# Routing six experts per token from the logits: fewer VectorE steps, two-byte one-hots with the choices innermost, and table matmuls one tile later

## The chip, the cores and the metric

The kernel runs on one core of a Trainium2 chip. A core has five engines that run side by side and wait for each other by semaphores: TensorE (PE, matrix products into PSUM), VectorE (DVE), ScalarE (ACT), GpSimd (POOL) and SyncE (SP), which here only starts transfers. The metric is the device time of one execution in microseconds. The median of three runs is 452.68 us (452.54 to 453.35).

## The reference, cut to what matters

Sixteen sequences of 128 tokens, each of 256 features, pass a cross-attention with long convolutions. After that, each token is normalised and goes through a mixture of 64 experts of which it uses six, besides a shared network:

```python
logits = xf @ gate_w.T                       # 2048 tokens x 64 experts
scores = jax.nn.softmax(logits, axis=-1)
gate_vals, idx = jax.lax.top_k(scores, 6)
fe = idx.reshape(-1)
onehot = (fe[:, None] == jnp.arange(64)[None, :]).astype(jnp.int32)
pos = take_along_axis(jnp.cumsum(onehot, axis=0) - 1, fe[:, None], axis=1)[:, 0]
keep = pos < 128                             # each expert has 128 places
buf = full((64, 128), N).at[fe, pos].set(token, mode='drop')
xe = xpad[buf]                               # the rows of each expert's tokens
...                                          # two products, silu, one product for each expert
routed = (op * gate_vals[:, None]).reshape(N, 6, D).sum(axis=1)
z = silu(xf @ sw1.T) * (xf @ sw3.T) @ sw2.T  # the shared network
return routed + z
```

The kernel's routing thus has to find for every token its six experts and their softmax weights, to count for every choice how many earlier choices went to the same expert (its rank), and to fill a table that tells for each expert and each rank the token's number.

## The kernel before, in words

Tokens are handled in 16 tiles of 128 (one token to a partition), four tiles to a group. The attention runs over four groups of 16 heads. For each head GpSimd makes products of keys and values (line 381), TensorE convolves them (lines 1007 to 1009, three accumulations into one of three PSUM banks), VectorE multiplies by the queries (line 531) and VectorE (line 543) or GpSimd (lines 397 to 402, seven of 16 heads) sums over one index. TensorE may start the convolution of head h + 2 when VectorE has done with head h - 1. At a group's end TensorE transposes the result (line 1025), VectorE adds it to the tokens (line 552) and takes their statistics (line 562), GpSimd makes the scales (lines 421 and 423) and ScalarE normalises a tile (line 852).

The routing of the tiles of one group is spread over the heads of the next, by hand: a step has a tick, tile t starts four heads after tile t - 1, and a step of tick k is done k heads after its tile's start. VectorE's table STEPS gives the tick and the place within a head (0 ahead of the product by the queries, 1 behind it, 2 behind the sum). TensorE has a list of its own, done two convolutions ahead of VectorE. In ticks: transposes of a tile (1, line 1036), router matmuls (2, line 1046, into PSUM region LOGIT), largest logit (3, line 580) and its negative (3, line 586), on ScalarE the exponential with its sum (line 863), on VectorE the reciprocal, the scores, the eight largest scores (5, lines 590 to 600), their indices and the copy of the six gates (6, lines 605 and 606), the cast of the indices into the row (6, line 610) and the one-hot of the six chosen experts (6, line 617); rank matmuls on TensorE (7, line 1066), multiplication of the one-hot by the ranks (7, line 626), the six ranks as a sum (8, line 633) and a one-hot of the ranks, 6 x 128 (8, line 639). ScalarE multiplies the expert one-hot by two parts of the token's number, the lane and the tile (line 904). At tick 9 TensorE adds the tile's counts to the ranks (line 1053) and puts the numbers into the table (line 1057).

Each engine handles its list strictly in order. The heads end with tile 9 on its way (LEFT is 9). The rest of the routing then runs in a written-out loop, beside six blocks of the shared network: per block TensorE has two matmuls for G and two for U (line 1079, each in two passes), ScalarE four steps on 512 columns (lines 877 to 882), GpSimd two products (lines 412 and 415). When the last tile is in the table, VectorE turns it into row numbers (lines 797 to 805) and GpSimd fetches the experts' rows (line 465). Then the experts run, one after the other.

Of the kernel before, what the change touches and what calls it, by code (L numbers as in the profile page):

```python
# [17 lines left out]
BF16 = mybir.dt.bfloat16  # L18
I32 = mybir.dt.int32
U32 = mybir.dt.uint32  # L20
# [40 lines left out]
def build(nc, x, ctxT, taps, dskip, gateT, wa, wb, sw13, sw2, out):  # L61
# [4 lines left out]
    with stack:  # L66
# [3 lines left out]
        def sem(name):  # L70
# [5 lines left out]
        tri = sb("tri", [P, P], BF16)  # L76
        upto = sb("upto", [P, P], BF16)
        iota_e = sb("iota_e", [P, E])
        iota_r = sb("iota_r", [P, CAP])
        lane1 = sb("lane1", [P, 1])  # L80
        tile_no = sb("tile_no", [P, B])
# [32 lines left out]
        top = sb("top", [P, 8])  # L114
        negm = sb("negm", [P, 1])
        ex = sb("ex", [P, E])
        silu_table = sb("silu_table", [1, 1])
        exsum = sb("exsum", [P, 1])
        rsum = sb("rsum", [P, 1])
        score = sb("score", [P, E])  # L120
        top8 = sb("top8", [P, 8])
        idx8 = sb("idx8", [P, 8], U32)
        onehot = sb("onehot", [P, 2, TOPK, E], BF16)
        rank = sb("rank", [P, TOPK, E])
        rank6 = sb("rank6", [P, TOPK])
        rank_hot = sb("rank_hot", [P, TOPK, CAP], BF16)
        token_hot = sb("token_hot", [P, TOPK, 2, E], BF16)
        tabf = sb("tabf", [P, E])
# [33 lines left out]
        TABLE = bank[7][:, 0:2 * E]  # L162
# [25 lines left out]
        xf_tr, xfT_ready, logit_done, negm_ready, ex_ready, router_step = [sem(n) for n in (  # L188
            "xf_transposed", "xfT_ready", "logit_done", "negm_ready", "ex_ready", "router_step")]
        top_done, rank_done, rank_used, rank6_ready, rank_hot_ready, hot_ready, table_done, table_step = [sem(n) for n in (  # L190
            "top_done", "rank_done", "rank_used", "rank6_ready", "rank_hot_ready", "token_hot_ready", "table_done", "table_step")]
# [15 lines left out]

        R_STEPS = 6
# [62 lines left out]
        def _(sp):  # L271
# [35 lines left out]
            with sp.Fori(0, GROUPS) as g:  # L307
                for j in range(GB):
                    t = GB * g + j
                    sp.wait_ge(xf_ready, t + 1)  # L310
                    sp.wait_ge(router_step, R_STEPS * t + R_STEPS)
                    sp.dma_start(xf_dram[bass.ds(t * P, P), :], rows[:, j, :]).then_inc(stored[j], 16)
# [27 lines left out]
        def _(pool):  # L340
# [20 lines left out]
            for to, step, base, lane in ((iota_r, 1, 0, 0), (lane1, 0, 1, 1), (tile_no, 1, 0, 0),  # L361
                                         (spare, 0, TOKENS + 1, 1)):
                pool.iota(to[:, :], pattern=[[step, to.shape[1]]], base=base, channel_multiplier=lane,
# [910 lines left out]
```

## Time and profile before

| what | value |
|---|---|
| median of three runs | 452.68 us |
| the profiled execution, whole | 455.02 us |
| its span in the profile | 453.3 us |
| VectorE busy | 273.7 us (60%) |
| TensorE matmuls busy | 347.7 us (77%) |
| GpSimd busy | 304.9 us (67%) |
| ScalarE busy | 126.1 us (28%) |

The profile is of one execution. Its span runs from the first to the last instruction; 1.7 us of the execution lie around it. It has three parts: attention, with routing from 64 us on, up to 158 us; the rest of the routing with the first blocks of the shared network, up to 207 us; and the experts. Matmuls overlap, so that six of them take less than six times their mean. TensorE has two clock levels, 1.2 and 2.4 GHz; PEclk is the mean granted clock as a share of the higher.

### The profile page before, as it was taken

To read this page: it belongs to the slowest core of one execution; us is meant where nothing else is said; L and a number is where in the kernel's file an instruction comes from. 1 tells how busy PE (TensorE), PEld (TensorE's weight loads), DVE (VectorE), ACT (ScalarE), POOL (GpSimd) and SP (SyncE) were. 2 spreads that over 40 slices of the span, in tenths; PEclk is the share of its full clock that TensorE was granted. 3 is DMA by queue.
4 is the path that set the end of the run, shared out by engine and by line. 5 is a ranking of instruction groups with operands and counts; after the bars stand their busy time and mean duration, and the time that the engine had idled before them with its cause. 6 is when DMAs were issued, how large, how long until landed. Compare 5 with 4: busy or idle time off the path is not lost.

```text
span 453.3 us, 6725 instructions
## 1 busy us (share of the span) xinstructions
PE 347.7 (77%) x1792; PEld 264.5 (58%) x1792; DVE 273.7 (60%) x889; ACT 126.1 (28%) x345; POOL 304.9 (67%) x380
## 2 busy tenths in 40 slices
PE   1878687586666379973999999999999999999100
PEld 0767586475565255532786776787666677876100
DVE  5999989989999986992333433343323234433144
ACT  2143012122222326761232333323223323233000
POOL 7599698887387113575577777777777878887510
PEclk9989989889969868996999999999999999999755
DMA  8999910000000000001599999998999987555579
GB/s 281 391 386 362 355 60 12 12 16 13 27 12 14 13 25 14 27 25 49 140 234 238 259 256 251 252 241 226 254 231 251 242 235 168 81 87 72 72 212 341
DMA packets 42324, 72.94 MB, mean 161 GB/s; under 512 B 4912, under 2 KB 31024, under 8 KB 42160
## 3 DMA queue, kind: packets, MB, share of 16 engines
q1 hardware_dynamic: 30000, 55.21, 36.4%
q0 software_dynamic: 12288, 17.31, 21.7%
q8 instruction: 15, 0.25, 0.2%
q14 instruction: 21, 0.17, 0.1%
HBM read 55.19 MB, written 17.31 MB: 160 GB/s over the span
## 4 chain that ended last, share of the span: by engine, by line
PE 40%; DVE 19%; DMA 16%; POOL 12%; issue 11%; ACT 1%; SPq 1%; DVEq 0%; POOLq 0%; ACTq 0%
DMA routed_sum<-prod,slot_token 11%; PE bank L1186 11%; POOL kv L381 5%; PE bank L1079 5%; DVE prod L531 5%; PE bank L1097 4%; PE bank L1205 4%; PE bank L1207 4%; DVE o L543 3%; PE bank L1171 2%; DMA qT<-token_rows,slot_token 2%; POOL prod L397 2%; DVE rank_hot L639 2%; PE bank L1007 2%; POOL routed_sum L478 2%
## 5 line engine op out<-in xcount | busy, mean ns | idle before, releaser
L478 POOL DMA_INDIRECT routed_sum<-prod,slot_token x64 | 101.4, 1585 | 36.8 <-issue 11.2
L1186 PE MATMUL bank<-w_sb,xn 128*128 128x352 f32 x256 | 87.9, 467 | 0.3 <-ACT xn L948 0.3
L465 POOL DMA_INDIRECT qT<-token_rows,slot_token x64 | 67.9, 1060 | 22.9 <-issue 15.8
L381 POOL TENSOR_TENSOR kv<-kT 128x256 f32<-128x256 f32 (+1 forms) x128 | 61.8, 512 | 11.0 <-PE bank L1009 11.0
L1007 PE MATMUL bank<-kv,T 128*128 128x192 f32 x128 | 38.5, 385 | 38.7 <-DVE prod L531 22.4
L1186 PEld LDWEIGHTS bank<-w_sb,xn 128*128 128x128 f32 x256 | 49.4, 194 | 28.8 <-issue 13.2
L781 DVE TENSOR_SCALAR prod<-bank,gate 128x256 f32<-128x256 f32 x64 | 30.9, 483 | 56.5 <-PE bank L1207 32.5
L770 DVE TENSOR_TENSOR he<-ge,bank 128x176 f32<-128x176 f32 x64 | 21.6, 337 | 71.4 <-ACT ge L956 71.4
L956 ACT ACTIVATE ge<-bank 128x176 f32<-128x176 f32 x64 | 20.3, 318 | 132.8 <-PE bank L1186 132.8
L531 DVE TENSOR_TENSOR prod<-bank,qT 128x128 f32<-128x128 f32 (+1 forms) x192 | 51.0, 320 | 3.0 <-POOL o L402 1.8
L1079 PE MATMUL bank<-kT,sw_sb 128*128 128x512 f32 (+1 forms) x96 | 49.7, 621 | 0.9 <-ACT prod L878 0.5
L1007 PEld LDWEIGHTS bank<-kv,T 128*128 128x128 f32 x128 | 22.3, 210 | 46.2 <-POOL kv L381 27.7
L543 DVE TENSOR_REDUCE o<-prod 128x64 f32<-128x512 f32 x39 | 41.6, 1069 | 0.0
L1205 PE MATMUL bank<-w_sb,xn 128*128 128x256 f32 x128 | 38.4, 382 | 2.1 <-issue 1.5
L1207 PE MATMUL bank<-wb_sb,xn 128*128 128x256 f32 x128 | 38.1, 379 | 0.0
L1008 PE MATMUL bank<-kv,T 128*128 128x192 f32 x128 | 34.5, 354 | 0.0
L397 POOL TENSOR_TENSOR prod<-prod 128x256 f32<-128x256 f32 x25 | 22.6, 906 | 17.3 <-PE bank L1025 12.1
L1009 PE MATMUL bank<-kv,T 128*128 128x192 f32 x128 | 34.1, 351 | 0.0
L1171 PEld LDWEIGHTS bank<-ident,qT 128*128 128x128 f32 x128 | 17.2, 143 | 28.5 <-issue 12.4
L1171 PE MATMUL bank<-ident,qT 128*128 128x128 f32 x128 | 25.5, 282 | 9.2 <-DMA qT<-token_rows,slot_token 8.5
L948 ACT ACTIVATE xn<-bank 128x256 f32<-128x256 f32 x64 | 24.6, 384 | 11.6 <-PE bank L1171 11.3
L1207 PEld LDWEIGHTS bank<-wb_sb,xn 128*128 128x128 f32 x128 | 24.3, 190 | 3.3
(117 smaller groups left out, 588.8 us busy)
## 6 DMA issues: line engine op xcount, KB each, us to landing
w_sb<-in_wa SPq DMA_DIRECT2D x64, 480.0 KB, 5.1
routed_sum<-blank SPq DMA_DIRECT2D x2, 2176.0 KB, 19.5
wb_sb<-in_wb SPq DMA_DIRECT2D x64, 48.0 KB, 5.0
token_rows<-rows SPq DMA_DIRECT2D x16, 136.0 KB, 1.7
T<-in_taps SPq DMA_DIRECT2D x4, 512.0 KB, 7.1
T<-routed_sum SPq DMA_DIRECT2D x4, 512.0 KB, 5.4
kT<-routed_sum SPq DMA_DIRECT2D x4, 512.0 KB, 5.6
out<-kT SPq DMA_DIRECT2D x4, 512.0 KB, 4.2
```

Of the source, the lines that this page charges most:

```text
L381: last = pool.tensor_tensor(kv[:, h % KVR, :, part].rearrange("p a (i j) -> p a i j", i=HH2), ki.unsqueeze(3).to_broadcast([P, LB * GB, HH ...
L465: pool.indirect_dma_start(out=xe[:, s, :], out_offset=None, in_=xf_dram, in_offset=bass.IndirectOffsetOnAxis(ap=slot_token[:, e:e + 1], ax ...
L478: pool.indirect_dma_start(out=acc_dram[i], out_offset=bass.IndirectOffsetOnAxis(ap=slot_token[:, e:e + 1], axis=0), in_=ye[:, j % YE_R, :] ...
L531: last = dve.tensor_tensor(prod[:, h % PR, :, i * HD:(i + HH2) * HD].rearrange("p a (i j) -> p a i j", j=HD)[:, :, :, j], yij, qh[:, :, i: ...
L543: dve.tensor_reduce(o[:, :, h * HD:(h + 1) * HD], prod[:, h % PR, :, :].rearrange("p a (i j) -> p a j i", j=HD), AX.X, ALU.add).then_inc(r ...
L1007: pe.matmul(y[:, 0:half], lhsT=T[:, h, 0:P], rhs=kv0, start=True, stop=True)
L1008: pe.matmul(y[:, half:2 * half], lhsT=T[:, h, P:2 * P], rhs=kv0, start=True, stop=False)
L1079: last = pe.matmul(out[0:rows_of, :], lhsT=sw13_sb[:, k, col + m * P:col + m * P + rows_of], rhs=kT[:, g, k * GB:(k + 1) * GB, :].rearrang ...
L1171: last = pe.transpose(XT[:, k * P:(k + 1) * P], xe[:, s, k * P:(k + 1) * P], ident[:, :])
L1186: last = pe.matmul(HH[j % 2][:, 0:2 * FI], lhsT=xeT[:, j % 2, k, :], rhs=w_sb[:, r, k * 2 * FI:(k + 1) * 2 * FI], start=k == 0, stop=k == 1)
L1205: pe.matmul(YE[:, 0:L], lhsT=heT[:, j % 2, 0, :], rhs=w_sb[:, r, 4 * FI:WA], start=True, stop=False)
L1207: pe.matmul(YE[:, 0:L], lhsT=heT[:, j % 2, 1, :], rhs=wb_sb[:, r, :], start=False, stop=True).then_inc(e_down, 1)
```

## The change

The six experts are taken from the logits and no longer from the scores: one search for the eight largest logits and one for their indices, which go into the row as integers, without a copy and a cast. ScalarE negates the largest logit, takes the exponential of all logits for the sum and, in one more step, of the six largest; VectorE has only the reciprocal and one multiplication of six elements left. The one-hots, the counting table and the ranks are fp16. In the one-hot of the ranks the six choices are the innermost index, so that all operands of that comparison are contiguous. The token's number is one fp16 number (up to 2048), so that ScalarE makes one product and the table has 64 columns and no longer 128. The table matmuls of tile t - 1 now follow the counts of tile t. Several small buffers are doubled. The ticks change:

```diff
             def largest(t, j):
                 dve.wait_ge(logit_done, t + 1)
...
+                dve.max(top[:, t % 2, :], LOGIT).then_inc(top_done, 1)
+
+            def best_experts(t, j):
                 dve.wait_ge(top_done, t + 1)
...
+                dve.max_index(rows[:, j, EXP:EXP + 8].bitcast(U32), top[:, t % 2, :], LOGIT).then_inc(index_done, 1)
+
+            def gates_of(t, j):
                 dve.wait_ge(ex_ready, t + 1)
...
+                dve.reciprocal(rsum[:, :], exsum[:, t % 2, :]).then_inc(rsum_ready, 1)
+                dve.wait_ge(rsum_ready, t + 1)
+                dve.tensor_scalar(rows[:, j, GATE:GATE + TOPK], ex6[:, t % 2, :], rsum[:, 0:1], None, ALU.mult
+                                  ).then_inc(gates_out, 1)
...
             def choose(t, j):
-                dve.wait_ge(router_step, t * R_STEPS + 6)
+                dve.wait_ge(index_done, t + 1)
...
             def rank_onehot(t, j):
                 dve.wait_ge(rank6_ready, t + 1)
-                if later(t):
-                    dve.wait_ge(table_done, t)
-                dve.tensor_tensor(rank_hot[:, :, :], iota_r[:, :].unsqueeze(1).to_broadcast([P, TOPK, CAP]),
-                                  rank6[:, :].unsqueeze(2).to_broadcast([P, TOPK, CAP]), ALU.is_equal
+                if later(t, 2):
+                    dve.wait_ge(table_done, t - 1)
+                dve.tensor_tensor(rank_hot[:, t % 2, :, :], iota_rk[:, :, :],
+                                  rank6[:, :].unsqueeze(1).to_broadcast([P, CAP, TOPK]), ALU.is_equal
                                   ).then_inc(rank_hot_ready, 1)
...
-            STEPS = ((3, 1, largest), (7, 1, rank_of_choice), (3, 2, negative),
-                     (5, 0, one_over), (5, 1, scores), (5, 2, best), (6, 0, best_experts), (6, 1, experts_out),
-                     (6, 2, choose), (8, 0, ranks), (8, 2, rank_onehot),)
+            STEPS = ((3, 1, largest), (3, 2, best_experts), (4, 0, choose), (4, 1, gates_of), (5, 1, rank_of_choice),
+                     (6, 0, ranks), (6, 1, rank_onehot),)
...
             def softmax(t):
+                act.wait_ge(index_done, t + 1)
+                act.activation(negm[:, :], top[:, t % 2, 0:1], ACT.Copy, scale=-1.0).then_inc(negm_ready, 1)
                 act.wait_ge(negm_ready, t + 1)
...
+                act.activation(ex[:, :], LOGIT, ACT.Exp, bias=negm[:, 0:1], scale=1.0, accum_out=exsum[:, t % 2, :])
+                act.activation(ex6[:, t % 2, :], top[:, t % 2, 0:TOPK], ACT.Exp, bias=negm[:, 0:1], scale=1.0
+                               ).then_inc(ex_ready, 1)
...
             def stage_table(t, j):
+                pe.wait_ge(hot_ready, t + 1)
+                pe.wait_ge(rank_hot_ready, t + 1)
+                for k in range(TOPK):
+                    last = pe.matmul(TABLE, lhsT=rank_hot[:, t % 2, :, k], rhs=token_hot[:, t % 2, k, :],
+                                     start=False, stop=k == TOPK - 1, skip_group_check=True)
+                last.then_inc(table_done, 1)
+
+            def stage_count(t, j):
                 pe.wait_ge(rank_used, t + 1)
...
+                last.then_inc(counted, 1)
+                if later(t):
+                    stage_table(t - 1, (t - 1) % GB)
...
-                for ticks, stage in ((1, stage_xf), (9, stage_table), (2, stage_router), (7, stage_rank)):
+                for ticks, stage in ((1, stage_xf), (7, stage_count), (2, stage_router), (5, stage_rank)):
```

The line numbers of the changed kernel are smaller by 3 to 18 in the engines' parts: line 531 becomes 528, 543 becomes 540, 617 becomes 599, 626 becomes 608, 639 becomes 622, and on TensorE 1007 becomes 983, 1036 becomes 1012, 1046 becomes 1022, 1066 becomes 1048, 1079 becomes 1061; the counts stand in line 1038 and the table matmuls in line 1030.

VectorE in the middle of a group, from the copy of one tile's gates (top) through the one-hot of its choices (onehot) to the multiplication by its ranks (rank); prod is the product by the queries. Before:

```order
L606 COPY rows<-top 128x6
L531 TENSOR_TENSOR prod<-bank,qT 128x8x32
L531 TENSOR_TENSOR prod<-bank,qT 128x8x4x4 x2
L610 CAST rows<-idx 128x6
L617 TENSOR_TENSOR onehot<-iota_e,rows 128x384
L531 TENSOR_TENSOR prod<-bank,qT 128x8x32
L531 TENSOR_TENSOR prod<-bank,qT 128x8x4x4 x2
L580 MAX top<-bank 128x8
L626 TENSOR_TENSOR rank<-onehot,bank 128x384
```

And with the change, from the largest logits of a tile to the multiplication by its ranks:

```order
L577 MAX top<-bank 128x8
L540 TENSOR_REDUCE o<-prod 128x8x8
L584 MAX_INDEX rows<-top,bank 128x8
L599 TENSOR_TENSOR onehot<-iota_e,rows 128x384
L528 TENSOR_TENSOR prod<-bank,qT 128x8x32
L528 TENSOR_TENSOR prod<-bank,qT 128x8x4x4 x2
L588 RECIPROCAL rsum<-exsum 128x1
L590 TENSOR_SCALAR rows<-ex,rsum 128x6
L528 TENSOR_TENSOR prod<-bank,qT 128x8x32
L528 TENSOR_TENSOR prod<-bank,qT 128x8x4x4 x2
L608 TENSOR_TENSOR rank<-onehot,bank 128x384
```

The one-hot moved from behind a cast to directly behind the index search of its tile, and two products and the gates, not one product and the next tile's maximum, stand between it and the multiplication.

TensorE in the middle of a group, four heads from the transposes of one tile (ident, rows) on; three matmuls with kv and T are a convolution, tri gives the ranks, upto the counts, rank_hot the table. Before:

```order
L1036 MATMUL bank<-ident,rows 128x128 x2
L1053 MATMUL bank<-onehot,upto 128x64 x6
L1057 MATMUL bank<-token_hot,rank_hot 128x128 x6
L1007 MATMUL bank<-kv,T 128x192
L1008 MATMUL bank<-kv,T 128x192
L1009 MATMUL bank<-kv,T 128x192
L1046 MATMUL bank<-gw,kT 128x64 x2
L1007 MATMUL bank<-kv,T 128x192
L1008 MATMUL bank<-kv,T 128x192
L1009 MATMUL bank<-kv,T 128x192
L1066 MATMUL bank<-onehot,tri 128x64 x6
```

And with the change:

```order
L1012 MATMUL bank<-ident,rows 128x128 x2
L1048 MATMUL bank<-onehot,tri 128x64 x6
L983 MATMUL bank<-kv,T 128x192
L984 MATMUL bank<-kv,T 128x192
L985 MATMUL bank<-kv,T 128x192
L1022 MATMUL bank<-gw,kT 128x64 x2
L983 MATMUL bank<-kv,T 128x192
L984 MATMUL bank<-kv,T 128x192
L985 MATMUL bank<-kv,T 128x192
L1038 MATMUL bank<-onehot,upto 128x64 x6
L1030 MATMUL bank<-token_hot,rank_hot 128x64 x6
```

The rank matmuls and the counts with the table have changed places: the ranks now stand right behind the next tile's transposes.

TensorE behind the heads, one tile and one block of the shared network (kT, sw_sb). Before:

```order
L1046 MATMUL bank<-gw,kT 128x64 x2
L1079 MATMUL bank<-kT,sw_sb 128x512 x2
L1053 MATMUL bank<-onehot,upto 128x64 x6
L1057 MATMUL bank<-token_hot,rank_hot 128x128 x6
L1036 MATMUL bank<-ident,rows 128x128 x2
L1079 MATMUL bank<-kT,sw_sb 128x512 x2
L1066 MATMUL bank<-onehot,tri 128x64 x6
```

And with the change:

```order
L1022 MATMUL bank<-gw,kT 128x64 x2
L1061 MATMUL bank<-kT,sw_sb 128x512 x2
L1012 MATMUL bank<-ident,rows 128x128 x2
L1038 MATMUL bank<-onehot,upto 128x64 x6
L1030 MATMUL bank<-token_hot,rank_hot 128x64 x6
L1048 MATMUL bank<-onehot,tri 128x64 x6
L1061 MATMUL bank<-kT,sw_sb 128x512 x2
```

The rank matmuls of the next tile moved ahead of the block's second half, and the table matmuls in the same place are those of a tile earlier.

## Rows read from the trace of the kernel before

**Rows 1.** Busy time by stretch: us, then each engine with instructions, granted clock, DMA.
```profile
84.00:122.00 38.00, 25.57 (x187) 23.06 (x185) 35.92 (x113) 8.47 (x22) 25.98 (x50) 0.91 0.04 13
166.00:208.00 42.00, 33.95 (x196) 18.14 (x196) 34.02 (x83) 25.99 (x58) 19.10 (x14) 0.91 0.06 21
```

**Rows 2.** Timeline of VectorE, one mid-group tile: start us, us, instruction, [idle before].
```profile
105.00 0.53 DVE L626 TENSOR_TENSOR rank<-onehot,bank 128x384 f32<-128x384 bf16 x1
...
107.69 0.94 DVE L639 TENSOR_TENSOR rank_hot<-iota_r,rank 128x768 bf16<-128x768 f32 x1
...
109.35 0.45 DVE L594 TENSOR_SCALAR score<-ex,rsum 128x64 f32<-128x64 f32 x1
...
110.72 0.21 DVE L600 MAX8 top<-score 128x8 f32<-128x64 f32 x1
...
111.29 0.39 DVE L606 COPY rows<-top 128x6 f32<-128x6 f32 x1
111.59 0.81 DVE L531 TENSOR_TENSOR prod<-bank,qT 128x256 f32<-128x256 f32 x3
112.32 0.15 DVE L610 CAST rows<-idx 128x6 f32<-128x6 uint32 x1
112.51 0.56 DVE L617 TENSOR_TENSOR onehot<-iota_e,rows 128x384 bf16<-128x384 f32 x1
...
113.97 0.55 DVE L626 TENSOR_TENSOR rank<-onehot,bank 128x384 f32<-128x384 bf16 x1
```

**Rows 3.** Timeline of TensorE, at a group's start and in its middle.
```profile
88.21 0.98 PE L1007 MATMUL bank<-kv,T 128*128 128x192 f32 x2 [3.55 <-POOL kv L381]
...
90.26 0.64 PE L1036 MATMUL bank<-ident,rows 128*128 128x128 f32 x2
...
108.97 0.38 PE L1036 MATMUL bank<-ident,rows 128*128 128x128 f32 x2
109.18 0.34 PE L1053 MATMUL bank<-onehot,upto 128*128 128x64 bf16 x6
...
112.54 0.56 PE L1007 MATMUL bank<-kv,T 128*128 128x192 f32 x2 [1.26 <-DVE prod L531]
...
113.59 0.34 PE L1066 MATMUL bank<-onehot,tri 128*128 128x64 bf16 x6
```

**Rows 4.** Timeline of TensorE behind the heads (PEld is a weight load).
```profile
182.09 0.34 PE L1053 MATMUL bank<-onehot,upto 128*128 128x64 bf16 x6
...
185.86 0.19 PEld L1079 LDWEIGHTS bank<-kT,sw_sb 128*128 128x128 f32 x1 [0.24 <-issue]
...
187.15 0.34 PE L1053 MATMUL bank<-onehot,upto 128*128 128x64 bf16 x6
...
188.26 0.49 PE L1057 MATMUL bank<-token_hot,rank_hot 128*128 128x128 bf16 x6 [0.77 <-DVE rank_hot L639]
...
190.71 0.53 PE L1046 MATMUL bank<-gw,kT 128*128 128x64 f32 x3
```

**Rows 5.** Timeline of all engines, from the end of the heads to the first fetch.
```profile
158.22 0.54 DVE L633 TENSOR_REDUCE rank<-rank 128x6 f32<-128x384 f32 x1
...
158.36 1.97 PE L1025 MATMUL bank<-ident,o 128*128 128x128 f32 x8 [1.99 <-DVE o L543]
...
161.71 1.41 DVE L552 TENSOR_TENSOR X<-X,bank 128x256 f32<-128x256 f32 x4
...
165.84 1.09 PE L1046 MATMUL bank<-gw,kT 128*128 128x64 f32 x4 [3.30 <-ACT ex L863]
...
173.83 0.64 PE L1046 MATMUL bank<-gw,kT 128*128 128x64 f32 x4
...
202.34 0.59 ACT L882 ACTIVATE prod<-bank 96x512 f32<-96x512 f32 x1 [1.53 <-PE bank L1079]
...
206.88 0.23 DVE L805 TENSOR_TENSOR slot_token<-tabf,empty 128x64 int32<-128x64 f32 x1
...
208.10 1.27 POOL L465 DMA_INDIRECT qT<-token_rows,slot_token  x1 [3.73 <-DVE slot_token L805]
```

More of the change, by code:

```diff
@@ L602, in best_experts @@
-            def best_experts(t, j):
-                dve.wait_ge(router_step, t * R_STEPS + 3)
-                dve.sem_inc(held, 1)
-                dve.max_index(idx8[:, :], top8[:, :], score[:, :]).then_inc(router_step, 1)
-                dve.tensor_copy(rows[:, j, GATE:GATE + TOPK], top8[:, 0:TOPK]).then_inc(router_step, 1)
-            def experts_out(t, j):
-                dve.wait_ge(router_step, t * R_STEPS + 5)
-                dve.tensor_copy(rows[:, j, EXP:EXP + TOPK], idx8[:, 0:TOPK]).then_inc(router_step, 1)
+                if later(t, GB):
+                    dve.wait_ge(onehot_ready, t - GB + 1)
@@ L632, in ranks @@
                     dve.wait_ge(rank_hot_ready, t)
-                dve.tensor_reduce(rank6[:, :], rank[:, :, :], AX.X, ALU.add).then_inc(rank6_ready, 1)
+                with nc.allow_low_precision(reason="one term of the sum is not zero, an integer below 2048"):
+                    dve.tensor_reduce(rank6[:, :], rank[:, :, :], AX.X, ALU.add).then_inc(rank6_ready, 1)
             def rank_onehot(t, j):
                 dve.wait_ge(rank6_ready, t + 1)
-                if later(t):
-                    dve.wait_ge(table_done, t)
-                dve.tensor_tensor(rank_hot[:, :, :], iota_r[:, :].unsqueeze(1).to_broadcast([P, TOPK, CAP]),
-                                  rank6[:, :].unsqueeze(2).to_broadcast([P, TOPK, CAP]), ALU.is_equal
+                if later(t, 2):
+                    dve.wait_ge(table_done, t - 1)
+                dve.tensor_tensor(rank_hot[:, t % 2, :, :], iota_rk[:, :, :],
+                                  rank6[:, :].unsqueeze(1).to_broadcast([P, CAP, TOPK]), ALU.is_equal
                                   ).then_inc(rank_hot_ready, 1)
@@ L900, in hot @@
                 act.wait_ge(onehot_ready, t + 1)
-                if later(t):
-                    act.wait_ge(table_done, t)
-                for v, of_token in ((0, lane1[:, 0:1]), (1, tile_no[:, t:t + 1])):
-                    act.activation(token_hot[:, :, v, :], onehot[:, t % 2, :, :], ACT.Identity, scale=of_token
-                                   ).then_inc(hot_ready, 1)
+                if later(t, 2):
+                    act.wait_ge(table_done, t - 1)
+                act.activation(token_hot[:, t % 2, :, :], onehot[:, t % 2, :, :], ACT.Identity, scale=token1[:, t:t + 1]
+                               ).then_inc(hot_ready, 1)
             for g in range(GROUPS):
@@ L1157, in _ @@
                         gate_or_up("g", n, k)
-                run((stage_table, u), (stage_xf, u + 3))
+                run((stage_xf, u + 3))
+                if u < B - 1:
+                    run((stage_count, u), (stage_rank, u + 1))
+                else:
+                    pe.wait_ge(rank_used, B)
+                    run((stage_table, u - 1), (stage_table, u))
                 if n < EARLY:
```

127 lines of the change are left out of this document (49 added, 78 removed).

## The prediction, made before the changed kernel ran

> **What bounds the kernel now.** I first read the table of engine busy time by stretch. From 84 to 122 us, where attention and routing run side by side, VectorE is busy 35.92 of 38 us, GpSimd 25.98 and TensorE 25.57 [rows 1]: VectorE sets the pace, and time that it loses or saves moves the end. From 166 to 208 us, the routing of the last tiles beside six blocks of the shared network, TensorE has 33.95 of 42 us and VectorE 34.02 [rows 1]: neither is full, so the order matters. What comes after (the experts) starts with the first fetch of rows at 208.10 [rows 5] and depends on nothing that this change touches, so I carry a shift of that fetch to the end unchanged.
>
> Then I read the timeline, one tile in the middle of a group. From one multiplication of the ranks to the next (105.00 to 113.97) a tile takes 8.97 us, four heads [rows 2]. TensorE's convolution of head h+2 starts 0.95 after VectorE starts its product for head h-1 (111.59 to 112.54), its last output has left 1.05 later, when the rank matmuls begin (113.59), and VectorE takes their result 0.38 after that [rows 2, 3].
>
> **Groups: what VectorE loses.** Per tile the change drops the score (0.45), the second maximum (0.21), the copy (0.39) and the cast (0.15): 1.20 us [rows 2]; the negation goes to ScalarE, which is idle for most of this stretch (8.47 of 38 us) [rows 1]. The rank one-hot of 768 elements takes 0.94 [rows 2]. With all operands two bytes wide and contiguous it has as many bytes as 384 four-byte elements, for which the expert one-hot takes 0.56 [rows 2]. The bounds are 0.94 (nothing gained) and 0.56; I take 0.56, whose byte count it matches: 0.38 saved. That price is shown by no row. The Trainium skill (VectorE: DVE Perf Modes, The perf-mode tier table) gives tensor_tensor double rate for two-byte operands in SBUF and none beyond; by its formula the step would be (384 + 151) / 0.96 GHz = 0.56 us, an estimate, and the sum would not change.
>
> **Groups: what VectorE gets.** The index search now stands right before the one-hot that reads it: a wait of about 0.15 for its end (its own time is not new). Reciprocal and gate scaling stand next to each other and the second waits for the first: about 0.20 (a six-element copy takes 0.15 to 0.39) [rows 2].
>
> The larger item is a new wait. Choosing moves from tick 6 to 4, the multiplication by the ranks from tick 7 to 5, and on TensorE the rank matmuls from the slot of tick 7 to that of tick 5. That slot also holds the transposes of the next tile, which stand ahead of them (0.21, 108.97 to 109.18) [rows 3]. So after the product of head h-1 starts, the ranks are there at 0.95 + 1.05 + 0.21 + 0.38 = 2.6 us. VectorE has between the two only that product, the gates and one more product, 0.72 + 0.28 + 0.72 = 1.7 (0.73 from 111.59 to 112.32) [rows 2]. It waits about 0.88 per tile. The same sum for before gives 2.38 (111.59 to 113.97) against some 2.26 of work, a wait of 0.12. Queued behind the waiting multiplication are the sum of head h-2, the rank sum and the next product, for which TensorE waits in turn. New wait: 0.76.
>
> Per tile: -1.20 - 0.38 + 0.15 + 0.20 + 0.76 = -0.47, so 8.5 in place of 8.97. Seven tiles lie in the middle of a group: -3.3. Two lie at a group's start, where TensorE has stood idle for 3.5 us and comes back at the lower clock: a convolution then takes 2.05 (88.21 to 90.26) [rows 3], and the wait becomes about 2.3; there the gain is gone and I count 0. Against that, the rank sum and rank one-hot of tile 8 now stand before the end of the heads and no longer behind it: +1.0. The heads therefore end about 2.3 us sooner. If the new wait does not arise, it is 0.76 x 9 = 6.8 more; if the one-hot keeps its price, 0.38 x 7 = 2.7 less.
>
> **After the heads.** T is 158.22, where VectorE has finished the last sum; the first fetch is at 208.10, T + 49.9 [rows 5]. Its parts are: to the router matmuls of tile 11, 7.6 (165.84); to those of tile 12, 8.0 (173.83); three more tiles, 16.9 (190.71) [rows 4]; the rest, 17.4.
>
> First part. Before, VectorE does 3.5 us of routing for tiles 8 and 9 ahead of the residual sums (158.22 to 161.71) [rows 5], and the router of tile 11 waits 3.30 for the softmax of tile 10 (165.84) [rows 5], whose negated maximum stands behind the statistics of the last group. Now only the one-hot of tile 9 (0.56) comes first; its rank matmuls stand ahead of the eight transposes (1.97 at the lower clock) [rows 5], so the transposes end at T + 2.9. Router matmuls, maximum and index of tile 10 stand ahead of the statistics: T + 4.3. The softmax now takes three ScalarE steps, about 0.9. The router of tile 11 starts at T + 5.2. Saved 2.4.
>
> Second part. The 8.0 us of before are at the lower clock. TensorE's own work of a tile at full clock is 5.06 (182.09 to 187.15, from one count to the next without an idle gap) [rows 4]. Statistics and normalisation for tile 12 hold the transposes to about T + 8, so 5.8 is the least. I take 6.5, between 5.8 and 8.0: by this walk TensorE idles 1.4 us before this part, not 3.30. Saved 1.5.
>
> Third part. The periods of before average 5.63, since the six table matmuls wait for the rank one-hot of their own tile (0.77 at 188.26) [rows 4]. Now they read a one-hot that is one tile old. VectorE was busy for 34.02 us over some seven tiles [rows 1], 4.9 each, and loses at least the 1.20 and 0.38 of above, so that TensorE's 5.06 becomes the bound. ScalarE, busy 25.99 of 42 us [rows 1], trades one 384-element product for two small steps and stays below. I take 5.2, three times: 15.6. Saved 1.3.
>
> The rest. Two blocks of TensorE work, less the transposes of tiles that no longer come: 9.0. Then ScalarE copies the last block out (0.59, 202.34) [rows 5] and only then multiplies the last one-hot (I take as long again), table matmuls 0.5, two closing steps in place of five (0.23 each, 206.88) [rows 5], and 1.0 until the fetch starts: 12.2 against 17.4. Saved 5.2.
>
> Together T + 39.5: 10.4 saved, with bounds of 7.6 and 11.5 (first period at 8.0, the other periods at 5.63; or 5.8 and 5.06).
>
> **The sum.** 2.3 + 10.4 = 12.7 us. The profiled execution took 455.02 (span 453.3); it would take 442.3. It lies 2.34 above the median of 452.68, and the forecast goes by that median: **440.0**. The set-up (a larger counting table on GpSimd before 5 us, while it waits for VectorE until 6.2 us) and the rows of the experts I count at nothing.
>
> **Rivals.**
> 1. *The rank wait does not arise*, as TensorE gets ahead or keeps its clock: 6.8 more, and up to 1 us in the second part: 432 to 434. For it speaks that neither multiplication of [rows 2] shows an idle time ahead of it; against it stands the sum of 2.6 against 1.7.
> 2. *The new rank one-hot keeps its price* of 0.94: 442.7. VectorE's slack hides it after the heads.
> 3. *The strided weights are slow to load.* The table's stationary operand now has its columns 12 bytes apart. Six two-byte loads with their matmuls now take 0.34 (113.59) [rows 3], one four-byte load 0.19 (185.86) [rows 4]. If each load became as slow as that, a table would cost 6 x 0.13 = 0.8 more: in the groups TensorE's idle time hides it, behind the heads it adds 0.8 to seven tiles, 5.6: 445.6. The Trainium skill speaks for this one (SBUF — State Buffer, Door 1: The DMA port swizzle): reads that go on to a new 16-byte line each time pay a penalty, and at 12 bytes most do. The Trainium skill (TensorE: Matmul & The Clock Gate, Weight-path perf modes) says, the other way, that its fast load takes strided columns too; no row here decides between them.
> 4. *Slower than before: the clock.* With the rank matmuls of each tile awaited by VectorE, each at the lower clock, the wait is 2.3 in place of 0.9 in seven tiles (+9.8), and the periods after the heads are 8.0 in place of 5.2 (four of them, +11.2, and +1.5 in the second part): 462. [...]
> 5. *Nothing changes at the end*, because something behind the fetch sets it: 452.7. The experts begin with an idle TensorE that waits for this fetch, which speaks against it.
>
> **How the numbers follow.** Forecast 0.60 (437 to 443), rival 1 0.14, rival 2 0.10, rival 3 0.10, rival 4 0.04, rival 5 0.02. The range of 433 to 446.5 leaves out half of rival 1, all of 4 and 5, and a little of the rest, under 0.2. Faster by over 0.2% (0.9 us, about what a measurement of this kernel can tell from no change) 0.94, within it 0.02, slower 0.04.
>
> **What would show it.** Right: VectorE idles about 0.9 us ahead of each rank multiplication within the heads, named as waiting for the rank matmuls; the rank one-hot takes 0.56; router matmuls follow each other by 5.1 to 5.3 us behind the heads; the first fetch is near 195.4. Wrong: a rank one-hot of 0.94; six table matmuls of clearly over 0.34; periods above 5.5; a fetch that comes sooner without an end that comes sooner by as much.

## The result, and the profile after

The changed kernel takes 438.65 us (median of four runs, 436.64 to 441.56), the kernel before 453.01 beside it; the ratio is 0.967, 95% interval 0.960 to 0.975. The profiled execution took 439.69, its span 438.0 in place of 453.3. Some executions of a kernel are slower than the rest; medians here and below leave them out, and only the trace of run 7 is of such a one (451.48 us, where its eight others have a median of 449.07).

T is again the point where VectorE has the last attention sum. It moved from 158.22 to 155.51, the first fetch from 208.10 [rows 5] to 193.39. So 2.7 us were gained among the heads and 12.0 between T and the fetch; 0.6 of the 15.3 lie behind it.

Busy time by stretch (columns as in [rows 1]):

```profile
84.00:122.00 38.00, 26.65 (x191) 24.40 (x192) 35.19 (x104) 8.68 (x28) 27.16 (x54) 0.91 0.05 16
157.00:194.00 37.00, 31.61 (x209) 18.44 (x207) 26.20 (x73) 26.50 (x66) 18.27 (x15) 0.96 0.08 28
```

VectorE is still nearly full within the heads. Behind them it is busy for 26 of 37 us, and TensorE for 32.

A tile in the middle of a group, VectorE's timeline (answers to [rows 2]):

```profile
100.79 0.56 DVE L608 TENSOR_TENSOR rank<-onehot,bank 128x384 f32<-128x384 f16 x1 [0.59 <-PE bank L1048]
...
103.44 0.55 DVE L622 TENSOR_TENSOR rank_hot<-iota_rk,rank 128x768 f16<-128x768 f16 x1
...
106.77 0.81 DVE L528 TENSOR_TENSOR prod<-bank,qT 128x256 f32<-128x256 f32 x3
107.50 0.15 DVE L588 RECIPROCAL rsum<-exsum 128x1 f32<-128x1 f32 x1
107.69 0.72 DVE L590 TENSOR_SCALAR rows<-ex,rsum 128x6 f32<-128x6 f32 x1
108.33 0.81 DVE L528 TENSOR_TENSOR prod<-bank,qT 128x256 f32<-128x256 f32 x3
109.37 0.56 DVE L608 TENSOR_TENSOR rank<-onehot,bank 128x384 f32<-128x384 f16 x1 [0.24 <-PE bank L1048]
```

The tile takes 8.58 us (100.79 to 109.37) in place of 8.97. The rank one-hot takes 0.55, not 0.94. The rank multiplication waits for TensorE, which in the middle of a group it did not before (only at the two groups' starts, 0.84 and 0.83), and comes 2.60 after the product at 106.77 starts.

Behind the heads, TensorE's timeline (answers to [rows 4, 5]):

```profile
156.44 1.95 PE L1001 MATMUL bank<-ident,o 128*128 128x128 f32 x8
...
161.03 0.63 PE L1022 MATMUL bank<-gw,kT 128*128 128x64 f32 x4 [1.47 <-ACT ex L840]
...
166.90 0.55 PE L1022 MATMUL bank<-gw,kT 128*128 128x64 f32 x4
...
171.71 0.55 PE L1022 MATMUL bank<-gw,kT 128*128 128x64 f32 x4
...
174.06 0.34 PE L1038 MATMUL bank<-onehot,upto 128*128 128x64 f16 x6
174.24 0.44 PE L1030 MATMUL bank<-token_hot,rank_hot 128*128 128x64 f16 x6
174.51 0.34 PE L1048 MATMUL bank<-onehot,tri 128*128 128x64 f16 x6
...
181.27 0.55 PE L1022 MATMUL bank<-gw,kT 128*128 128x64 f32 x4
```

Router matmuls (line 1022) follow each other by 5.87 and then 4.81, 4.75, 4.81, with no idle time of TensorE in the last three. The table matmuls there waited up to 0.77 before [rows 4]. And the end, all engines:

```profile
189.59 1.64 DVE L622 TENSOR_TENSOR rank_hot<-iota_rk,rank 128x768 f16<-128x768 f16 x1
...
191.37 0.44 PE L1030 MATMUL bank<-token_hot,rank_hot 128*128 128x64 f16 x6 [0.97 <-ACT token_hot L880]
191.85 0.28 DVE L776 TENSOR_SCALAR empty<-bank,spare 128x64 f32<-128x64 f32 x1 [0.62 <-PE bank L1030]
192.17 0.22 DVE L778 SCALAR_TENSOR_TENSOR slot_token<-bank,empty 128x64 int32<-128x64 f32 x1
193.39 1.28 POOL L462 DMA_INDIRECT qT<-token_rows,slot_token  x1 [1.00 <-DVE slot_token L778]
```

### The profile page after: what moved, and what is told of

Read it like the earlier page. It is cut to its first block, busy times and chain, and to the rows that moved or that the text cites. A ratio compares the mean times of both kernels' runs of the same rounds, so it can differ in the third digit from the quotient of the medians.

```text
span 438.0 us, 6628 instructions
## 1 busy us (share of the span) xinstructions
PE 340.5 (78%) x1786; PEld 261.1 (60%) x1786; DVE 256.2 (58%) x822; ACT 124.0 (28%) x361; POOL 303.6 (69%) x379
## 4 chain that ended last, share of the span: by engine, by line
PE 30%; DMA 16%; POOL 11%; issue 11%; DVE 4%; ACT 0%; SPq 0%; DVEq 0%; POOLq 0%
DMA routed_sum<-prod,slot_token 12%; PE bank L1172 8%; PE bank L1061 6%; POOL routed_sum L475 6%; PE bank L1079 3%; PE bank L1191 3%; PE bank L1193 3%; POOL qT L462 3%; DMA qT<-token_rows,slot_token 2%; PE bank L1157 2%; DMA kT<-routed_sum 2%; POOL kv L378 1%; DVE prod L528 1%; PE bank L983 1%; PE bank L1182 1%
## 5 line engine op out<-in xcount | busy, mean ns | idle before, releaser
L378 POOL TENSOR_TENSOR kv<-kT 128x256 f32<-128x256 f32 (+1 forms) x128 | 63.8, 527 | 9.5 <-PE bank L985 9.4
L1061 PE MATMUL bank<-kT,sw_sb 128*128 128x512 f32 (+1 forms) x96 | 47.6, 600 | 0.0
L394 POOL TENSOR_TENSOR prod<-prod 128x256 f32<-128x256 f32 x25 | 19.2, 767 | 16.8 <-DVE prod L528 13.6
```

Source lines behind the costliest of these rows:

```text
L378: last = pool.tensor_tensor(kv[:, h % KVR, :, part].rearrange("p a (i j) -> p a i j", i=HH2), ki.unsqueeze(3).to_broadcast([P, LB * GB, HH ...
L1061: last = pe.matmul(out[0:rows_of, :], lhsT=sw13_sb[:, k, col + m * P:col + m * P + rows_of], rhs=kT[:, g, k * GB:(k + 1) * GB, :].rearrang ...
```

## The experiments

The marks of all kernels, each from its own trace (us). "Periods" is the mean of the three that follow the first; "rest" runs from the last router matmuls to the fetch. The ratio is to the kernel before, with its 95% interval.

| kernel | median | ratio | T | T to router 11 | first period | periods | rest | fetch |
|---|---|---|---|---|---|---|---|---|
| before | 453.0 | 1 | 158.22 | 7.62 | 7.99 | 5.63 | 17.39 | 208.10 |
| changed | 438.65 | 0.967 (0.960-0.975) | 155.51 | 5.52 | 5.87 | 4.79 | 12.12 | 193.39 |
| changed, again | 438.58 | 0.970 (0.963-0.977) | 155.89 | 5.50 | 5.87 | 4.79 | 12.11 | 193.75 |
| 1 four-byte rank one-hot | 441.67 | 0.977 (0.969-0.985) | 160.14 | 5.50 | 6.55 | 4.69 | 11.78 | 198.03 |
| 2 ranks behind a sum | 438.62 | 0.969 (0.963-0.975) | 153.52 | 5.50 | 5.88 | 4.79 | 12.11 | 191.38 |
| 3 gates undivided | 438.89 | 0.971 (0.967-0.976) | 157.18 | 5.51 | 6.55 | 4.79 | 12.11 | 195.73 |
| 4 table of the same tile | 439.62 | 0.970 (0.963-0.976) | 155.34 | 5.51 | 6.76 | 4.79 | 12.79 | 194.77 |
| 5 as 2, gates on ScalarE | 435.33 | 0.962 (0.958-0.966) | 150.79 | 5.52 | 7.87 | 4.79 | 12.12 | 190.67 |
| 6 ranks ahead of transposes | 440.24 | 0.974 (0.970-0.978) | 153.91 | 5.51 | 7.70 | 4.79 | 12.11 | 193.61 |
| 7 padded tiles | 449.07 | 0.991 (0.988-0.995) | 166.39 | 5.52 | 7.20 | 4.79 | 12.88 | 206.36 |
| 8 blocks one tile earlier | 437.19 | 0.964 (0.958-0.970) | 155.83 | 5.50 | 5.88 | 5.05 | 9.80 | 192.15 |
| 9 edits 5, 6 and 8 | 427.80 | 0.946 (0.941-0.951) | 148.76 | 4.50 | 5.70 | 4.79 | 9.63 | 182.96 |
| 10 padded behind the heads | 443.16 | 0.978 (0.973-0.982) | 156.37 | 5.51 | 5.87 | 4.79 | 13.63 | 195.75 |
| 11 the same, table as in 4 | 446.60 | 0.985 (0.980-0.991) | 155.72 | 5.52 | 6.79 | 5.57 | 14.44 | 199.17 |

T is the start of the instruction behind the last attention sum. Executions of neighbouring kernels overlap in time, so the marks decide; each is of one trace. From the fetch to the end of the span the fourteen traces take 239.9 to 245.2 us, the two of the changed kernel alone 244.6 and 241.9, though no run's edit aims at that part: a shift of the fetch by 2 us need not show in a median. The first row that matters is the changed kernel run again:

> The changed kernel once more, unaltered, as the yardstick for the runs beside it. Both theories: about 438 us, last attention sums at 155.5 us, first fetch of the experts at 193.4 us, each within 1 us.

Its marks agree to 0.4 us at T and 0.04 us from there on. Shifts of T below are against 155.7, the mean of the two traces.

### What sets the time among the heads

**1. The rank one-hot with four-byte operands.**

```diff
-        iota_rk = sb("iota_rk", [P, CAP, TOPK], F16)
+        iota_rk = sb("iota_rk", [P, CAP])
-        rank_hot = sb("rank_hot", [P, 2, CAP, TOPK], F16)
+        rank_hot = sb("rank_hot", [P, 2, TOPK, CAP], F16)
...
```

> The rank one-hot alone goes back to four-byte operands with the ranks innermost, so the table matmuls load contiguous weights again. Theory (VectorE's work sets a tile's time among the heads): the one-hot lasts 0.94 us in place of 0.55, the end of the last sums moves from 155.5 to about 159 us (nine tiles by 0.4), and the stretch from there to the first fetch stays at about 38 us, since TensorE sets the periods there; the kernel is 3.6 to 4 us slower. Rival A (the rank path sets a tile's time, and the one-hot lies behind it): the last sums stay within 1 us of 155.5. Rival B (strided weights cost TensorE something): the six table matmuls, 0.27 us from start to start in the changed kernel, get shorter.

T came at 160.14, 4.4 us later: 0.39 in each tile (the middle tiles take 8.98 us, not 8.58) and 0.8 for a wait that the second tile did not have (there the granted clock is 0.63 from 76 to 80 us, 1.00 in the changed kernel). The theory holds, rival A falls. Rival B is right too, in a small size:

```profile
184.10 0.34 PE L1030 MATMUL bank<-token_hot,rank_hot 128*128 128x64 f16 x6
184.28 0.34 PE L1048 MATMUL bank<-onehot,tri 128*128 128x64 f16 x6
```

With contiguous weights the six table matmuls take 0.18 from start to start, against 0.27 (174.24 to 174.51 above), and the periods are shorter by just that 0.10.

**3. Less work ahead of the rank multiplication.**

```diff
-                dve.reciprocal(rsum[:, :], exsum[:, t % 2, :]).then_inc(rsum_ready, 1)
-                dve.wait_ge(rsum_ready, t + 1)
-                dve.tensor_scalar(rows[:, j, GATE:GATE + TOPK], ex6[:, t % 2, :], rsum[:, 0:1], None, ALU.mult
-                                  ).then_inc(gates_out, 1)
+                pass
...
```

> The gates are left undivided: ScalarE writes the exponentials into the row, and VectorE does neither the reciprocal nor the scaling by it, so the weights of the chosen experts, and the output with them, are other numbers; all else is computed as before. It takes 0.6 to 0.8 us of work out of each tile, and all of it stands between the product that TensorE reads and the rank multiplication. Theory (in the tiles with a wait the path over TensorE of 2.6 us sets when the ranks come, and work ahead of them only shortens the wait): the waits grow by what is removed, to 0.9 us or so in a tile in the middle, the last sums end at most 1.5 us sooner. Rival (VectorE's work alone sets a tile's time): 0.64 to 0.83 for each of nine tiles, some 6.5 us sooner.

VectorE's waits from 84 to 157 us (total, times, longest), in the changed kernel:

```profile
DVE rank L608 <- PE bank L1048: 4.6, 6, 1.6
```

and here:

```profile
DVE rank L604 <- PE bank L1042: 9.2, 6, 2.5
```

Each of these waits grew by the work removed (0.24 to 1.06 in a middle tile), and the tile still takes 8.58 us. From the second rank multiplication to T it is 76.6 us here (80.59 to 157.18), 76.7 in the changed kernel (78.79 to 155.51). T is 1.5 later, not sooner: the second tile too now waits 1.47 for ranks, at a lower granted clock (0.67 from 76 to 80 us, 1.00 in the changed kernel). In the tiles with a wait the path over TensorE sets when the ranks come; work in front of it is free.

**2 and 6. A shorter wait.** Run 2 puts the ranks behind a sum on VectorE, run 6 moves TensorE's transposes behind the rank matmuls:

```diff
-            ... (5, 1, rank_of_choice), (6, 0, ranks), (6, 1, rank_onehot),)
+            ... (5, 2, rank_of_choice), (6, 1, ranks), (7, 0, rank_onehot),)
```

```diff
-                for ticks, stage in ((1, stage_xf), (7, stage_count), (2, stage_router), (5, stage_rank)):
+                for ticks, stage in ((5, stage_rank), (1, stage_xf), (7, stage_count), (2, stage_router)):
```

> The rank multiplication, the ranks and their one-hot each move one place later in VectorE's order, behind an attention sum of 0.99 us. Theory (the waits at the rank multiplication, about 5.2 us in nine tiles of the changed kernel, are lost time on the bound engine): the waits shrink to under 1 us together, the last sums end at about 151.5 us, 4 us sooner, the stretch behind stays at about 38 us, and the kernel is about 4 us faster. Rival (another wait stands right behind, on the heads' products or on TensorE): waits of the sums or of the index matrices take their place, and less than 1 us is gained.

> On TensorE the rank matmuls stand ahead of the transposes of the next tile, not behind them; the rest is the changed kernel. Theory (the 0.21 us of the transposes is on the path from the product to the ranks): in the tiles where VectorE waits for the ranks that wait shrinks by 0.2 us, at the lower clock by 0.4, and the last sums end 1.2 to 2 us sooner. Rival (VectorE is the bound also there, the wait is only where its slack shows): no change, within 0.5 us.

T came 2.2 us sooner in run 2, not 4: of 4.6 us of waits 2.3 stayed, as the groups' starts (0.99 and 0.66) and one tile at the lower clock (0.65; granted clock 0.50 from 107 to 109 us) want more than one sum to cover them. The fetch came 2.2 sooner too, but the median stayed (438.62), where 4 us had been expected. Run 6 gave 1.8, as expected. In run 6 nothing of it arrived at the fetch (193.61): the first period behind the heads took 7.70 us in place of 5.87, and its median is 1.6 above that of the changed kernel.

**5. The gate scaling on ScalarE, on top of 2.**

```diff
-                dve.tensor_scalar(rows[:, j, GATE:GATE + TOPK], ex6[:, t % 2, :], rsum[:, 0:1], None, ALU.mult
-                                  ).then_inc(gates_out, 1)
+            def gates_act(t):
+                act.wait_ge(rsum_ready, t + 1)
+                act.activation(rows[:, t % GB, GATE:GATE + TOPK], ex6[:, t % 2, :], ACT.Copy,
+                               scale=rsum[:, t % 2:t % 2 + 1]).then_inc(gates_out, 1)
```

> Ranks, rank sum and rank one-hot stand one place later on VectorE, behind an attention sum (as in the run that ended its last sums at 153.5 us), and the scaling of the gates goes to ScalarE. Theory (with the sum ahead of the ranks VectorE's work sets most tiles): VectorE loses the scaling, 0.23 us alone and 0.7 beside GpSimd, in nine tiles: the last sums end 2 to 5 us before 153.5, the stretch behind stays at 38 us. Rival A (TensorE or GpSimd is next: GpSimd works 20 of 35 us, TensorE 19): waits for the next values or products take its place, less than 1 us is gained. Rival B (ScalarE's step is in the way of the next softmax): the stretch behind the heads gets longer.

With the wait covered, the same work counts: T 150.79, 2.7 sooner than in run 2, and a middle tile of 7.64 us (99.08 to 106.72) without a wait. Part of it turned into waits elsewhere: 3.9 us of them are left (1.41 at each group's start, 1.08 in one more tile). Again 2.0 of it went in the first period (7.87).

**7. VectorE's removed work put back as idle steps.**

```diff
+            def padding(t, j):
+                dve.tensor_scalar(pad[:, 0:E], iota_e[:, :], 2.0, None, ALU.mult)
+                dve.max(pad[:, E:E + 8], iota_e[:, :])
+                for n in range(2):
+                    dve.tensor_copy(pad[:, E + 8 + n * TOPK:E + 8 + (n + 1) * TOPK], iota_e[:, 0:TOPK])
...
-                     (6, 0, ranks), (6, 1, rank_onehot),)
+                     (6, 0, ranks), (6, 1, rank_onehot), (6, 2, padding),)
...
```

> In every tile VectorE gets four idle steps on constants behind the rank one-hot, of the shapes that the change removed: one on 64 elements, one search for the maximum, two copies of six elements. They cost 0.8 us a tile, up to 1.2 where GpSimd works beside them. Theory (within the heads VectorE sets the time, behind them TensorE): the last sums end 7 to 11 us later than 155.7, and the periods from router to router behind the heads stay at 4.8 us, since VectorE idles 0.4 to 1.2 us in each there; the kernel is 7 to 11 us slower. Rival A (behind the heads VectorE sets the time as well): the periods rise by 0.8 too, 5 us more. Rival B (the rank path, not VectorE's work, sets a tile): the last sums stay within 2 us.

T 10.7 later, the median 10.5, the periods 4.79. Work behind the rank multiplication lengthens a tile in full (9.54 us, 94.54 to 104.08, for 8.58), work ahead of it not at all (run 3), and neither lengthens a period behind the heads. Rivals A and B fall. Part of the 10.7 is waits for ranks at the lower clock that the changed kernel does not have: 1.15 in the second tile, and 1.65 for 0.24 in two tiles in the middle of a group (granted clock 0.60 from 112 to 116 us, 1.00 in the changed kernel from 108 to 112). Ahead of the first of these TensorE had idled no longer than 1.44 us at a time:

```profile
111.98 0.98 PE L990 MATMUL bank<-kv,T 128*128 128x192 f32 x2 [1.44 <-POOL kv L379]
```

A convolution's first pair of matmuls takes 0.98 here, for 0.56 at 109.34. So the padding's effect on T is work and clock together.

### What sets the time behind the heads

**4, 10 and 11. The delayed table.** Run 4 undoes the delay by a tile. Run 10 pads VectorE behind the heads only, ahead of the rank one-hot; run 11 does both.

```diff
-                if later(t):
-                    stage_table(t - 1, (t - 1) % GB)
+                stage_table(t, j)
...
```

> The table matmuls go back behind the counts of their own tile. Theory (with the shorter choice and one-hots both operands are there about 0.5 us before TensorE comes to them, so the delay by a tile hides nothing behind the heads): the periods from router to router stay at 4.8 us, and the last sums and the first fetch stay within 0.5 us. Rival (the delay is what lets the periods shrink): TensorE waits at the table matmuls for the token product, the periods go back to about 5.5 us, and the first fetch comes some 3.5 to 4 us later.

> Behind the heads alone, VectorE gets five idle steps on constants ahead of each rank one-hot (two on 64 elements, one search for the maximum, two copies of six): 1.0 us a tile alone, 1.6 beside GpSimd, about the work that the change took away there. The table matmuls stay one tile late. Theory (TensorE sets the periods and the delay covers a late one-hot): the periods stay within 0.2 us of 4.8, the first fetch comes 1 to 2 us later, by the last tile's own chain only. Rival (VectorE's work was what stretched the periods to 5.6 before): they go to 5.4 or more.

> The same padding behind the heads, and the table matmuls back behind the counts of their own tile. Theory (the delay and the shorter work each do for the periods what the other would do alone, since the one-hot was 0.55 us early without the delay): TensorE waits 0.4 to 1.0 us at each table, the periods go to 5.2 to 5.8 us, and the first fetch comes 3 to 5 us later than with the padding alone. Rival (the periods of 5.6 had another cause, such as the chain over softmax, score and index): the periods stay within 0.3 us of 4.8 here too.

Run 4: the periods stay at 4.79. The fetch comes 1.5 us later from T than in the changed kernel, of which 0.9 is the first period and 0.7 the rest, where the table waits 0.51 for a one-hot slowed by GpSimd (1.22 us); within 0.5 us, as expected, it is at T but not at the fetch. Run 10: the periods stay, and the fetch comes 1.5 later from T, all of it in the rest. Run 11:

```profile
176.10 0.34 PE L1046 MATMUL bank<-onehot,upto 128*128 128x64 f16 x6
177.01 0.44 PE L1038 MATMUL bank<-token_hot,rank_hot 128*128 128x64 f16 x6 [0.57 <-DVE rank_hot L623]
```

TensorE waits 0.53 to 0.75 at each table, the periods are 5.57. So either edit alone, the delay or the shorter work as far as the padding stands for it, brings the periods down to TensorE's own work, and only with both undone do they grow. That they come so near the 5.63 of before is in part chance: TensorE's own work was 5.06 there, and it waited less.

**8 and 9. TensorE's idle stretch at the end of the heads.**

```diff
             run((stage_xf, LEFT + 1))
+            pe.wait_ge(x2_done, GB * (GROUPS - 1))
+            for unit in ("g", "u"):
+                for k in range(2):
+                    gate_or_up(unit, 0, k)
             run((stage_rank, LEFT))
...
-                n = u - LEFT
+                n = u - LEFT + 1
...
```

> TensorE gets the first of its six blocks of the shared network (four matmuls of 512 columns for the gate half, four for the other) ahead of the rank matmuls of tile 9, where it stands idle for 6 us in the changed kernel, and each further block one tile earlier; ScalarE's and GpSimd's steps on a block follow. Theory (behind the heads TensorE sets the periods, 4.8 us each, of which a block is 3.5, and the idle stretch is what drops its clock): the clock stays up longer or comes back sooner, the heads' end stays at 155.7, and the first fetch comes 2 to 4 us sooner than at the end of the sums + 37.9. Rival A (behind the heads VectorE's and ScalarE's chain of a tile sets the periods): within 1 us of + 37.9. Rival B (TensorE is late for the rank matmuls of tile 9, or ScalarE's copies of the block stand ahead of the softmax): the first part gets longer than 5.5 us, later than + 37.9.

> Four edits of this study together: ranks one place later on VectorE, the scaling of the gates on ScalarE, rank matmuls ahead of the next tile's transposes on TensorE, and the blocks of the shared network one tile earlier. If they add up: last sums at 150 us (the first two alone gave 150.8, and the third shortens the waits left at the groups' starts, 1.4 us each), the first fetch 34 to 37 us behind that, at 184 to 187, and a time of 429 to 432 us. Rival (the clock, which came back up only 10.6 us after the last sums where the heads ended soonest, takes the gain back): the fetch at 188.5 or later, 433 to 436 us.

Run 8 gains 1.6 us between T and the fetch, less than hoped: 2.3 in the rest, less 0.8 since TensorE now waits 0.56 in one period for ScalarE. It left 2.60 us of idle time ahead of the rank matmuls of tile 9, and the clock fell all the same. In run 9 the sums end sooner, 1.24 us of idle time are left, and it did not fall. These matmuls in run 8 and in run 9:

```profile
156.44 0.49 PE L1049 MATMUL bank<-onehot,tri 128*128 128x64 f16 x6 [2.60 <-DVE onehot L599]
```

```profile
149.37 0.35 PE L1057 MATMUL bank<-onehot,tri 128*128 128x64 f16 x6 [1.24 <-DVE onehot L598]
```

Windows from T on, 5 and 6 us each (columns as above): the changed kernel, run 6 and run 9.

```profile
155.50:160.50 5.00, 3.43 (x20) 3.04 (x20) 3.40 (x13) 0.80 (x3) 0.00 (x0) 0.58 0.08 28
160.50:166.50 6.00, 4.71 (x32) 2.70 (x33) 5.22 (x21) 3.43 (x13) 1.22 (x2) 1.00 0.08 27
```

```profile
153.90:158.90 5.00, 3.43 (x20) 3.04 (x20) 3.39 (x13) 0.80 (x4) 0.00 (x0) 0.50 0.08 28
158.90:164.90 6.00, 5.48 (x22) 3.27 (x23) 4.02 (x18) 2.69 (x11) 1.22 (x2) 0.50 0.08 27
```

```profile
148.80:153.80 5.00, 2.41 (x25) 2.20 (x26) 3.98 (x18) 4.04 (x11) 0.00 (x0) 1.00 0.00 0
153.80:159.80 6.00, 5.41 (x34) 2.88 (x34) 5.17 (x16) 3.91 (x13) 3.93 (x4) 1.00 0.15 51
```

In run 6 TensorE goes through the same sequence of matmuls as in the changed kernel, at a granted clock of 0.50 (the level of 1.2 GHz) in both windows, 11 us; in the changed kernel it was back at 1.00 in the second. Why it came back later in runs 1, 3, 4, 5, 6, 7 and 11 is open; the length of the idle stretch alone does not tell, as it was 6.05 us in the changed kernel and in run 3, 5.61 in run 6 and 3.40 in run 4. In run 5 it was back 11.9 us after the last sums (0.50 up to 162.50, 0.83 from there to 163.00), not 10.6. Run 9 beats both kernels and what was expected of it: 427.80 us, 0.946 of before (0.941 to 0.951), its fetch at 182.96, 10.6 us ahead of the mean of the changed kernel's two.

## Why the prediction was right, and where not

The forecast was 440.0 (433 to 446.5), the result 438.65. The 1.35 us between them are less than the spread of the four executions (436.64 to 441.56), so the marks of the trace say more: the fetch was forecast near 195.4 and came at 193.39. Step by step:

- **VectorE's terms in the groups.** The one-hot's 0.56 measured 0.55, and run 1 shows its worth where VectorE bounds: 0.39 a tile. From the double rate that the Trainium skill (VectorE: DVE Perf Modes, The perf-mode tier table) gives for a two-byte tensor_tensor the prediction estimated 0.56; the trace agrees with 0.55.
- **The new wait.** The path of 2.6 us measured 2.60, the middle tile 8.58 for the predicted 8.5. But the wait is 0.24 to 0.59 in five of the seven middle tiles and absent in two, not the 0.88 named: the scaling of six gates, costed with the reciprocal at 0.28, lasts 0.72 beside GpSimd and fills the wait. The step "VectorE idles about 0.9 us ahead of each rank multiplication" missed in what it would show, not in time; run 3 shows that work and wait trade one for one there. At a group's start the wait is 1.64, not 2.3; it was 0.84 before.
- **The heads' end.** 2.3 sooner predicted, 2.7 measured (2.3 in the second trace).
- **To router 11.** T + 5.2 predicted, T + 5.5 measured.
- **First period.** 6.5 taken between 5.8 and 8.0, since TensorE would idle 1.4 us ahead of it and not 3.30. It idled 1.47, and the period was 5.87, at the lower end since the clock was back by then (1.00 from 160.50 on). But runs 1, 3 to 7 and 11 idled the same 1.47 and took 6.55 to 7.87 for nearly the same instructions. So the bounds were right, the reason for the place between them was not, and that the changed kernel got the lower end is luck as far as the runs show.
- **Periods, the term that was off most.** Forecast 5.2, with bounds of 5.06 and 5.63; they are 4.79, outside the bounds. The step that missed is "TensorE's own work of a tile at full clock is 5.06": it was read off an order that changed. Table matmuls of 64 columns in place of 128 take 0.27 for 0.34, from start to start, counts 0.18 ahead of the table for 0.31, and router matmuls 0.39 for 0.47. Three periods by 0.4 are 1.2 us. Nor did the table matmuls' wait alone make the 5.63 of before. It was 0.29 in the first of the three periods and 0.77 in the last [rows 4]; in the middle one TensorE waited 0.50 for ScalarE:

```profile
176.71 0.49 PE L1057 MATMUL bank<-token_hot,rank_hot 128*128 128x128 bf16 x6 [0.29 <-DVE rank_hot L639]
...
180.29 1.96 PE L1079 MATMUL bank<-kT,sw_sb 128*96 128x512 f32 x4 [0.50 <-ACT prod L878]
```

That TensorE would be the bound is shown by runs 7 and 10. The prediction put it down to the one-hot that is one tile old and to VectorE's shorter work; runs 4, 10 and 11 show that either would have done.

- **The rest.** 12.2 predicted, 12.1 measured. With 5.3 us it is the largest saving, and no run singles it out, nor the 2.1 saved to router 11. The trace of before shows steps beside GpSimd at several times their price, and TensorE waiting for the last of them:

```profile
198.05 1.01 DVE L606 COPY rows<-top 128x6 f32<-128x6 f32 x1
...
199.84 1.27 DVE L610 CAST rows<-idx 128x6 f32<-128x6 uint32 x1
201.15 1.57 DVE L617 TENSOR_TENSOR onehot<-iota_e,rows 128x384 bf16<-128x384 f32 x1
...
202.78 0.35 PE L1066 MATMUL bank<-onehot,tri 128*128 128x64 bf16 x6 [0.47 <-DVE onehot L617]
```

In this part TensorE waited 4.4 us in all before, and 0.97 with the change, which has neither copy nor cast.

- **Behind the fetch.** A shift was carried to the end unchanged: 14.7 at the fetch, 15.3 at the end of the span. As this part takes 244.6 and 241.9 us in the two traces of the changed kernel, an agreement to 0.6 is luck; what is shown is that no more than some 3 us went or came there.
- **Together.** The misses add up to the 2.0 us by which the fetch was early: 0.4 at T, 0.3 the other way to router 11, 0.6 in the first period, 1.2 in the three periods, 0.1 in the rest.

**The signs.** Of the four signs of being right only the one-hot's came as written (0.55). The waits were shorter than 0.9, the periods below 5.1, the fetch two us early. One sign of being wrong came: the row of the six table matmuls shows 0.44 (174.24), clearly over 0.34. It is the cost that rival 3 names, in a small size.

**The rivals.** Rival 2 (one-hot at 0.94) is out by its row. Rival 3 named a real cost at eight times its size. One weight load of the table, in the trace of the changed kernel and in that of run 1 (ns, least, median and most):

```profile
L1030 PEld LDWEIGHTS bank<-token_hot,rank_hot x96: 124/143/145, 82.8 to 191.6; 128*128 128x128 f16 x96
```

```profile
L1030 PEld LDWEIGHTS bank<-token_hot,rank_hot x96: 95/98/98, 85.6 to 196.2; 128*128 128x128 f16 x96
```

Steps of 12 bytes cost 45 ns a load and 0.10 us a table against contiguous weights, not the 0.8 taken; the narrower tables hide even that. By the rule of the Trainium skill (SBUF — State Buffer, Door 1: The DMA port swizzle) such reads pay for each new line; the traces agree in direction. Rival 1 (no wait) did not come; run 2, which covers half of the wait, gains 2.2 us at T. Rival 4 did not come to this kernel (the granted clock from 84 to 122 us is 0.91 before and after), but what it describes is real: in run 7 two middle tiles wait 1.65 for ranks at the lower clock. Rival 5 did not come.

## What to carry to other kernels

Before costing work on the fullest engine, look for a wait right behind it: there, taking 0.8 us a tile away gave nothing (run 3), and once the wait was covered moving the scaling alone gave 2.7 us over the heads (5). Read the bound that takes over from the new order of instructions, matmul by matmul, not from the old period. And fill the idle stretch of TensorE ahead of a dependent phase with work that is due later: run 8 gained 1.6 us by it between T and the fetch. The gain of run 6 was lost to a low clock right behind that stretch, and in run 9, where the clock did not fall, the gains came through. That the filled stretch is what kept the clock up there is likely but not shown: run 9 makes four edits at once, and in run 8 the clock fell.

## What the runs showed of the hardware

- A step on six elements takes 0.23 us alone and 0.37 to 1.12 beside GpSimd (line 590); the longest began at 181.27, beside a product of GpSimd from 181.09 to 182.36, and ended with it, at 182.39. The rank one-hot of 0.55 took 1.64 at 189.59 beside GpSimd's products. The Trainium skill (SBUF — State Buffer, SBUF: two separate sides) calls the pair of ports that both use an exclusive lock; these rows agree.
- Two-byte weights of 128 columns, 12 bytes apart, load in 143 ns (median of 96 in the changed kernel), contiguous ones in 98 (run 1).
- After an idle stretch of TensorE the same sequence ran its first period in 5.87 to 7.87 us, by when the clock came back (changed kernel, runs 1 to 7, 10 and 11).
- The clock also fell without a long idle stretch just ahead: in run 7 at 111.98, behind idle times of 1.37, 0.70 and 1.44 us.
